# Every second attention unit's scores read by one VectorE instruction over four PSUM banks

### Which function is being tuned?

```python
q = _fq_sym(q, axis=-1)          # 127 steps per row and head
k = _fq_sym(k, axis=-1)
v = _fq_sym(v, axis=2)
attn = jnp.einsum('bhqd,bhkd->bhqk', q, k)      # 16 heads, 2048 x 2048
attn = jax.nn.softmax(attn.astype(jnp.float32), axis=-1)
attn = _fq_unsigned(attn, axis=-1)              # 255 steps, scale is the row's maximum
out = jnp.einsum('bhqk,bhkd->bhqd', attn, v)
```

### Which lines change?

The first 32 units stay in two halves (in other banks: first halves in 0, 1, second halves in 4, 5, and the work of the first layer in 2, 3 and 7). From unit 32 on every even unit is read by one instruction of 2048 columns over four banks, and every odd unit in two halves. In a cycle of four units the whole units lie in banks 0 to 3 and 2 to 5, the odd units' first halves in 4, 5 and 0, 1, and their second halves in 0, 1 and 4, 5. VectorE's order is: whole unit, first half and second half of the next, whole unit, and so on. TensorE writes, at an even unit, the second half of the unit before, then the two banks of the whole unit that are free, then its other two; at an odd unit the first half. A whole unit counts in the semaphores of the second halves (`sb_mm`, `max_b`).

```diff
--- before.py
+++ after.py
@@ -161,7 +161,7 @@
               L0_ffn_gamma, L1_xattn_Wq, L1_xattn_bq, L1_xattn_bp)
         keep["wp"] = keep["ctx"]
         o_all = early[:, :].rearrange("p (t d) -> p t d", t=T)
-        attention_and_experts(nc, whole, tensors, bank, both, keep, qT, o_all, x_kept, L1_xattn_Wp, L1_ffn_gate_up_proj,
+        attention_and_experts(nc, whole, tensors, ps, bank, both, keep, qT, o_all, x_kept, L1_xattn_Wp, L1_ffn_gate_up_proj,
                               L1_ffn_down_proj, out_rows)
 
 
@@ -1482,7 +1482,7 @@
         self.steps(pool, step)
 
 
-def attention_and_experts(nc, whole, tensors, bank, both, keep, qT, o_all, x_kept, wp, gu, dn, out_rows):
+def attention_and_experts(nc, whole, tensors, ps, bank, both, keep, qT, o_all, x_kept, wp, gu, dn, out_rows):
 
 
 
@@ -1499,7 +1499,7 @@
         NS, NP, NW, NV = 4, 4, keep["words"].shape[1], 2
 
         WIDEN_LAG, PV_LAG, OUT_LAG = 5, 8, 10
-        SA, SB, O_BANK = (0, 4), 2, 6
+        A_PEELED, B_PEELED, O_BANK = 0, 4, 6
         q_tile, sq_tile, q_in = keep["q_tile"], keep["sq_tile"], keep["q_in"]
         score = sb("score", [P, NS, ROWS])
         smax = sb("smax", [P, NS, 2])
@@ -1532,8 +1532,8 @@
         qmax, qrec = sb("t_qmax", [P, TPG * NH]), sb("t_qrec", [P, TPG * NH])
         AMAX, CLAMP, REC, SCALE = range(4)
         WQ, WK, WV, WO = range(4)
-        X_BANK, Y_BANK, Z_BANK = 4, 5, 7
-        SINGLE = BODY
+        X_BANK, Y_BANK, Z_BANK = 2, 3, 7
+        WHOLE, FIRST, SECOND = (0, 2), (4, 0), (0, 4)
 
         x_moments, x_step, z_step, q_step, h_step = map(sem, ("x_moments", "x_step", "z_step", "q_step", "h_step"))
         late_mm, late_copied, late_inverse = map(sem, ("late_mm", "late_copied", "late_inverse"))
@@ -1548,9 +1548,19 @@
         def group_rows(g):
             return x_all[:, TPG * g:TPG * g + TPG, :]
 
-        def home(at):
-
-            return SA[0] if at.first() and at.k < SINGLE else SA[at.k % 2]
+        def whole_home(at):
+
+            return WHOLE[at.k // 2 % 2]
+
+        def half_home(at, half):
+
+            if at.first():
+                return (A_PEELED, B_PEELED)[half]
+            return (FIRST, SECOND)[half][at.k // 2 % 2]
+
+        def firsts(at):
+
+            return at.k + 1 if at.first() else BODY + BODY // 2 * (at.i - 1) + (at.k + 1) // 2
 
         block = stack.enter_context(nc.Block())
 
@@ -1578,6 +1588,9 @@
 
             def first(self):
                 return self.peeled and self.i == 0
+
+            def even(self):
+                return self.k % 2 == 0
 
             def slot(self):
                 return self.k % BODY // NH
@@ -1651,11 +1664,11 @@
 
         @block.tensor
         def _(pe):
-            def scores(at, half):
-                for n in range(2):
-                    c = HALF * half + 512 * n
-                    last = pe.matmul(bank((home(at), SB)[half] + n), q_tile[:, at.slot(), at.head() // 2, at.head() % 2, :],
-                                     keep["kT"][:, at.head() // 2, c:c + 512], start=True, stop=True)
+            def scores(at, home, blocks):
+                for n in blocks:
+                    last = pe.matmul(bank(home + n - blocks[0]),
+                                     q_tile[:, at.slot(), at.head() // 2, at.head() % 2, :],
+                                     keep["kT"][:, at.head() // 2, 512 * n:512 * n + 512], start=True, stop=True)
                 return last
 
             def turn32(dst, src):
@@ -1725,22 +1738,45 @@
                     pe.wait_ge(x_step, X2_SEVEN)
                     row_product(bank(Y_BANK), rT, keep["w1q"], k - 29)
 
+            def before_home(at):
+
+                return SECOND[(at.k // 2 + 1) % 2]
+
+            def whole_order(at):
+
+                return ((2, 3), (0, 1)) if at.k // 2 % 2 == 0 else ((0, 1), (2, 3))
+
+            def firsts_before(at):
+
+                return BODY + BODY // 2 * (at.i - 1) + at.k // 2
+
             def step(at):
 
-                if at.exists():
-                    if at.head() == 0:
-                        pe.wait_ge(q_in[at.slot()], 48 * at.i + 48)
-                    if at.first() and 0 < at.k < SINGLE:
+                if at.exists() and at.head() == 0:
+                    pe.wait_ge(q_in[at.slot()], 48 * at.i + 48)
+                v = at.before(1)
+                if at.first():
+                    if at.k:
                         pe.wait_ge(max_a, at.k)
-                    elif at.at_least(2):
-                        pe.wait_ge(max_a, at.unit() - 1)
-                    scores(at, 0).then_inc(sa_mm, 1)
-                if at.first():
+                    scores(at, half_home(at, 0), (0, 1)).then_inc(sa_mm, 1)
                     rest(at.k)
-                v = at.before(1)
-                if v.exists():
-                    pe.wait_ge(max_b, v.unit())
-                    scores(v, 1).then_inc(sb_mm, 1)
+                    if v.exists():
+                        pe.wait_ge(max_b, v.unit())
+                        scores(v, half_home(v, 1), (2, 3)).then_inc(sb_mm, 1)
+                elif at.even():
+
+                    if v.exists():
+                        pe.wait_ge(max_b, at.unit() - 1)
+                        scores(v, before_home(at), (2, 3)).then_inc(sb_mm, 1)
+                    if at.exists():
+                        free, later = whole_order(at)
+                        scores(at, whole_home(at) + free[0], free)
+                        pe.wait_ge(max_a, firsts_before(at))
+                        scores(at, whole_home(at) + later[0], later).then_inc(sb_mm, 1)
+                elif at.exists():
+
+                    pe.wait_ge(max_b, at.unit() - 1)
+                    scores(at, half_home(at, 0), (0, 1)).then_inc(sa_mm, 1)
                 v = at.before(PV_LAG)
                 if v.exists():
                     pe.wait_ge(widened, v.unit() + 1)
@@ -1751,18 +1787,16 @@
                         last = pe.matmul(bank(O_BANK + v.slot())[:, cols], pT[:, v.k % NV, n, :],
                                          keep["v_int"][:, n, cols], start=(n == 0), stop=(n == KB - 1))
                     last.then_inc(pv_mm, 1)
-                if at.first() and at.k == SINGLE - 1:
-                    pe.wait_ge(max_a, SINGLE)
+                if at.first() and at.k == BODY - 1:
                     pe.wait_ge(q_step, Q_INT + Q_OUT)
 
             def meanwhile(k):
                 if k == 0:
                     pe.wait_ge(o_made, E)
-                    pe.wait_ge(max_a, UNITS)
+                    pe.wait_ge(max_a, firsts(At(UNITS // BODY - 1, BODY - 1, True)))
                     experts.first_turned(pe)
                 if k in (1, 3):
                     pe.wait_ge(experts_in, 16 * (2 * E + 1))
-                    pe.wait_ge(max_b, UNITS)
                     experts.first_projected(pe, k // 2)
 
             steps(pe, PV_LAG, step, meanwhile)
@@ -1903,25 +1937,56 @@
                     queries_divided(LAST, 2)
                     query_integers(2)
 
+            def four(home):
+                return ps[:, home:home + 4, :].rearrange("p b r -> p (b r)")
+
+            def room(at):
+
+                dve.wait_ge(exp_made, at.unit() - NS + 1)
+
+            def first_half(at, n_first):
+
+                dve.wait_ge(sa_mm, n_first)
+                if at.at_least(NS):
+                    room(at)
+                n = at.k % NS
+                dve.tensor_scalar(score[:, n, 0:HALF], both(half_home(at, 0)), 1.0, None, ALU.mult, ALU.max,
+                                  accum_out=smax[:, n, 0:1]).then_inc(max_a, 1)
+
+            def second_half(v, home):
+
+                dve.wait_ge(sb_mm, v.unit() + 1)
+                dve.wait_ge(max_a, v.k + 1 if v.first() else firsts_of(v))
+                n = v.k % NS
+                dve.tensor_scalar(score[:, n, HALF:ROWS], both(home), 1.0, smax[:, n, 0:1], ALU.mult, ALU.max,
+                                  accum_out=smax[:, n, 1:2]).then_inc(max_b, 1)
+
+            def firsts_of(v):
+
+                return BODY + BODY // 2 * (v.i - 1) + (v.k + 1) // 2
+
+            def all_scores(at):
+
+                dve.wait_ge(sb_mm, at.unit() + 1)
+                room(at)
+                n = at.k % NS
+                dve.tensor_scalar(score[:, n, :], four(whole_home(at)), 1.0, None, ALU.mult, ALU.max,
+                                  accum_out=smax[:, n, 1:2]).then_inc(max_b, 1)
+
             def step(at):
-                if at.exists():
-
-                    dve.wait_ge(sa_mm, at.unit() + 1)
-                    if at.at_least(NS):
-                        dve.wait_ge(exp_made, at.unit() - NS + 1)
-                    n = at.k % NS
-                    dve.tensor_scalar(score[:, n, 0:HALF], both(home(at)), 1.0, None, ALU.mult, ALU.max,
-                                      accum_out=smax[:, n, 0:1]).then_inc(max_a, 1)
+                v = at.before(1)
                 if at.first():
+                    first_half(at, at.k + 1)
                     rest(at.k)
```

(17 more changed lines are left out.)

### What does the profiler show before the change?

One profiled execution on the slowest core, in us unless ns is written; L12 is line 12 of the kernel. 1 busy time (PEld: TensorE's weight loads), 2 busy tenths in 40 slices (PEclk: granted clock), 3 DMA queues, 4 the chain that ended last, 5 costly groups with the idle time before them and its releaser, 6 DMA issues.

```text
span 1013.5 us, 22141 instructions
## 1 busy us (share of the span) xinstructions
PE 721.3 (71%) x7484; PEld 448.2 (44%) x7573; DVE 881.6 (87%) x1638; ACT 720.4 (71%) x778; POOL 649.7 (64%) x637
## 2 busy tenths in 40 slices
PE   5888889897565666666666666666666666756897
PEld 4677677775322332233233333333323333324797
DVE  2768888889698999899999999999999999996433
ACT  3475555554567767889899899899899889996220
POOL 3323223333145678889889889889889889889100
PEclk9999999998676779688988889888898798799799
DMA  7312343442335649786566566566566565557301
GB/s 265 58 32 50 72 88 83 88 68 40 61 63 84 120 95 200 149 122 121 108 116 123 107 121 120 108 116 123 104 124 117 111 121 113 112 112 132 46 41 42
DMA packets 358536, 103.38 MB, mean 102 GB/s; under 512 B 345670, under 2 KB 356188, under 8 KB 358492
## 3 DMA queue, kind: packets, MB, share of 16 engines
q1 hardware_dynamic: 358288, 102.81, 51.4%
q10 hardware_dynamic: 204, 0.02, 0.0%
HBM read 13.39 MB, written 3.15 MB: 16 GB/s over the span
## 4 chain that ended last, share of the span: by engine, by line
DVE 31%; issue 28%; PE 7%; DMA 3%; POOL 2%; DVEq 1%; ACT 1%; SPq 1%; POOLq 0%; ACTq 0%
DVE s_score L1913 17%; DVE s_score L1923 11%; DMA v1T<-s_prob 3%; PE ps L1332 2%; POOL s_pT L2040 2%; PE ps L1657 1%; PE ps L1291 1%; PE ps L1342 1%; PE ps L1751 1%; ACT s_prob L1985 1%; PE ps L1316 1%; DVE qT L1418 0%; DVE qT L1432 0%; DVEq L1911 0%; SPq L1611 0%
## 5 line engine op out<-in xcount | busy, mean ns | idle before, releaser
L1985 ACT ACTIVATE s_prob<-s_score,s_bias,sq_tile 128x2048 uint8<-128x2048 f32 x256 | 535.9, 2093 | 86.7 <-POOL s_bias L2031 76.0
L1657 PE MATMUL ps<-kT,v1T 128*128 128x512 bf16 x942 | 345.7, 447 | 227.5 <-DVE s_score L1923 199.3
L2040 POOL TENSOR_SCALAR s_pT<-v1T 128x2048 bf16<-128x2048 uint8 x256 | 486.0, 1899 | 24.7 <-DMA v1T<-s_prob 4.4
L1923 DVE TENSOR_SCALAR_CACHE_REDUCE s_score<-ps,s_smax 128x1024 f32<-128x1024 f32 x256 | 327.5, 1279 | 1.4 <-PE ps L1657 1.4
L1913 DVE TENSOR_SCALAR_CACHE_REDUCE s_score<-ps 128x1024 f32<-128x1024 f32 x256 | 312.2, 1220 | 14.3 <-PE ps L1657 7.3
L1657 PEld LDWEIGHTS ps<-kT,v1T 128*128 128x128 bf16 x1024 | 62.6, 99 | 369.0 <-DVE s_score L1923 348.5
L1751 PEld LDWEIGHTS ps<-x_all,s_pT 128*128 128x128 bf16 x4096 | 148.7, 100 | 91.2 <-issue 39.3
L1751 PE MATMUL ps<-x_all,s_pT 128*128 128x16 bf16 x4096 | 145.9, 172 | 6.7 <-POOL s_pT L2040 6.7
L2031 POOL TENSOR_SCALAR s_bias<-s_smax,sq_tile 128x1 f32<-128x1 f32 x256 | 67.7, 265 | 81.8 <-DVE s_score L1923 33.2
L1169 POOL TENSOR_SCALAR f_k<-f_k 128x512 bf16<-128x512 f32 x8 | 4.9, 618 | 75.9 <-DVE f_k L1046 75.9
L1985 ACT ACTIVATION_READ_ACCUMULATOR s_prob<-s_score,s_bias,sq_tile 128x1 f32 x256 | 47.8, 187 | 0.0
(11 more groups left out here) (204 smaller groups left out, 924.3 us busy)
## 6 DMA issues: line engine op xcount, KB each, us to landing
v1T<-qT SPq DMA_DIRECT2D x32, 128.0 KB, 2.8
v1T<-s_prob SPq DMA_TRANSPOSE x256, 3.1
ctx<-in_ctx SPq DMA_DIRECT2D x8, 256.0 KB, 3.2
qT<-in_L_ffn_w SPq DMA_DIRECT2D x2, 1024.0 KB, 6.8
late<-in_L_ffn_gate_up_proj SPq DMA_DIRECT2D x4, 512.0 KB, 5.9
out<-qT SPq DMA_DIRECT2D x4, 512.0 KB, 2.7
x_all<-in_x SPq DMA_DIRECT2D x1, 1792.0 KB, 12.3
x_kept<-x_all SPq DMA_DIRECT2D x4, 256.0 KB, 2.5
```

What stands on the lines that cost most here:

```text
L1657: last = pe.matmul(bank((home(at), SB)[half] + n), q_tile[:, at.slot(), at.head() // 2, at.head() % 2, :], keep["kT"][:, at.head() // 2, c ...
L1923: dve.tensor_scalar(score[:, n, HALF:ROWS], both(SB), 1.0, smax[:, n, 0:1], ALU.mult, ALU.max, accum_out=smax[:, n, 1:2]).then_inc(max_b, 1)
L1985: act.activation(prob[:, at.k % NP, :], score[:, n, :], ACT.Exp, bias=bias[:, n:n + 1], scale=sq_tile[:, at.slot(), 0, at.head():at.head() ...
L2040: pool.tensor_scalar(pT[:, v.k % NV, :, :].rearrange("p (w j) q -> p w j q", j=2), words[:, v.k % NW, :].bitcast(U8).rearrange("p (w q j) ...
```

### How fast was the old version?

| what | value |
|---|---|
| time, median of 3 runs | 1021.68 us (1019.55 to 1022.5) |
| time of the profiled execution | 1015.24 us |
| its span in the profile | 1013.5 us |
| busy over the span: PE, DVE, ACT, POOL | 71%, 87%, 71%, 64% |
| 700 to 800 us: busy PE, DVE, ACT, POOL | 66.8, 99.6, 90.4, 89.4 us |
| 700 to 800 us: mean granted clock of TensorE | 0.86 of full speed |
| ScalarE's exponential, mean, and its accumulator read | 2.09 us and 0.19 us |
| VectorE's accumulator read behind each half | 0.08 us |
| GpSimd's gaps near 702 us: widening to bias, bias to widening | 0.10 us and 0.08 us |

### What did the forecast say?

From unit 32 on the attention was taken as bound by VectorE, busy 99.5 us of each 100. The sum was 16 - 1 - 7 = 8 us less, giving 1013.5 us, range 1004 to 1026.

### Did it help?

New time over old: 1.0069, so slower.

Measured: 1027.39 us (median of 9 runs, 1023.72 to 1032.5) against 1021.08 us before (9 runs, 1019.55 to 1022.5). The ratio is 1.0069, 95% interval 1.0047 to 1.0091: the kernel became slower by 0.7%. The profiled execution has a span of 1025.7 us.

The account below looks back on a forecast made before the run.

Parts of the forecast that it names:

- the joined read: On VectorE from unit 32 on: reading every second unit at once saves 0.14 us per two units, 16 us over 112 pairs.
- TensorE's burst: Six banks between two VectorE reads: at half clock about 0.4 us stall in a quarter of 112 pairs, 7 us taken.
- The discount for short spells: In TensorE's half-clock stalls of VectorE: up to 12 us was taken as 7 us because the spells are short.
- The rival named in the forecast: On TensorE: denser bursts keep half clock half of the time, stalls cost 24 us, time 1031 us; slower given 0.23.
- GpSimd's limit: GpSimd's work in the attention: two units cannot go much under 4.68 us, VectorE would need 4.65; takes back 1 us.

### Why was the prediction wrong?

The forecast was 8 us less, by joining two reads (16 us), less 1 us for GpSimd and 7 us for TensorE at its half clock. The time rose by 6 us. The step that failed is a term that the forecast put at nothing: it priced an odd unit in the new order as in the old one, 1.14 us from the first half to the next read and 1.21 us from the second, with no wait between them.

**The main cause: the new order puts the two halves of an odd unit next to each other on VectorE, and the second half, which starts from the first half's maximum, waits for it to end.** Before, two halves of other units stood between them, and a half started 0.08 us ahead of its predecessor's end. Now it starts 0.13 us behind it: 1.36 us from start to start instead of 1.14. Over 112 pairs (each a whole unit and an odd one) that is 24 us, more than the 16 us of the joined read. The trace of before could not show this wait, but the diff could: the wait on `max_a` was for an instruction three back on VectorE and is now for the one directly ahead. With this wait cut, the second half starting from the older maximum of the unit before, the changed kernel took 1012.86 us in place of 1027.39, a ratio of 0.9916 (0.9887 to 0.9945) to the kernel before: it is slower with the wait and faster without. That 1012.86 us is so near the forecast of 1013.5 is in part luck, since in its trace the whole units still lose 17 us behind the second halves, not 7. With only such a wait added to the kernel before, for a result that was not read, the interval went from 1.14 to 1.35 us and the time from 1020.23 to 1060.15 us.

**The joined read saved what was forecast.** A whole unit takes 2.21 us to the next start (2.29 us busy), against 2.35 us for two halves: 0.14 us times 112, 16 us.

**TensorE's burst was right in its mechanism and half in its size.** The forecast said that six banks between two reads would stall VectorE by about 0.4 us per pair at the half clock, in a quarter of the pairs, up to 12 us, and took 7 us because the spells of half clock are short. Its own terms, 2.6 us of matmuls in 2.35 us, give 0.25 us and not 0.4. In the trace of after, 35 of the 112 whole units were made at a granted clock of 0.50 to 0.55, and these started 1.56 us (median) behind the second half ahead of them; the 56 made at full clock started 1.21 us behind it, with no stall. So a stall was 0.35 us. In all the whole units lost 14 us, of which one wait for ScalarE was 1.2. With the wait of the second half cut, the whole units made at 0.50 to 0.55 started 1.71 us (median) behind, 0.50 us late: the wait that the forecast had missed also gave TensorE time. With half of the columns of each score matmul left out, at a clock of 0.50 all through, the stalls went and the time fell from 1027.39 to 1016.18 us. The discount for short spells was not to be made: of the 56 bursts that met the half clock, 35 lay in it wholly or nearly so.

**The sum.** From unit 32 on: 16 us less for the joined read, 24 us more for the wait, 14 us more for TensorE. About 11 us came back: the 14 divisions at the ends of tiles fill part of the wait (0.51 instead of about 0.72 us added each, 3 us), and the kernel before had three long waits for ScalarE near 400 us (4 us) and many small stalls (another 4 us), of which little is left after. That leaves 11 us for the stretch in the two profiled executions, of 12.2 us between their spans; the medians of nine runs differ by 6.3 us. When TensorE has slack, the changed kernel and the one before, both with half of the columns, took 1016.18 and 1017.62 us, and no difference is resolved. So the loss took both: without the wait the changed kernel was faster than the one before, and without TensorE's stalls it was level with it. The wait is the larger of the two: cutting it took 14.5 us off, while slack for TensorE took 11.2 us off the changed kernel and 2.6 off the one before.

**The rival named in the forecast** (TensorE at the half clock half of the time, 1031 us) came near the time by another road: the mean clock between 500 and 900 us went from 0.87 only to 0.83.

**GpSimd's limit** of 4.68 us for two units was not reached in the changed kernel, whose pairs took 4.78 us. With the wait cut most pairs ran at 4.57 us and four in a row came to 4.59 us each, but no eight in a row to less than 4.70, with the divisions and TensorE's stalls among them; whether GpSimd would hold back a longer stretch stays open.

On waits between VectorE instructions: the Trainium skill, VectorE: DVE Perf Modes, "Two Vector instructions with no wait between them", says that an instruction that its rule holds starts only when every earlier one has finished; "The DRAIN you can't avoid" on the same page says that one that is not held starts earlier. The trace agrees, with 1.14 us from start to start behind an instruction of 1.22 us. That second section of the Trainium skill also reports that eight copies took equally long with a semaphore after each and with one at the end. Here a wait on the instruction directly ahead, added to the kernel before, cost 0.21 us each time, and for such a wait the measurement decides.

### What carries over to other kernels?

When a change reorders instructions on the engine that sets the pace, list for each instruction what it waits for and how far back on its own engine that stands: an instruction that waits for its direct predecessor pays here 0.21 us, and the old order had hidden it by setting other units' work between. A fused instruction saves one start; count the starts that the new order exposes against it. And price a burst on a second engine at each of its clocks, without a discount that no row supports.

### What did the hardware show?

- On VectorE a read of 1024 columns that waits for nothing recent starts 0.08 us ahead of its predecessor's end, where the accumulator's read begins; one that waits for its predecessor starts 0.13 us behind the end (1.35 us from start to start instead of 1.14), whether it reads the result or not (in the kernel before with the wait added it does not).
- TensorE's granted clock was 0.50 all through 500 to 900 us when each score matmul made 256 columns, in both orders, against 0.87 before and 0.83 after with 512. Less work on TensorE, a lower clock, and yet a time that was not longer:

```profile
500.00:900.00 400.00, 255.23 (x3318) 169.62 (x3319) 389.74 (x519) 362.04 (x333) 357.88 (x333) 0.50 0.60 116
```

This is the changed kernel with 256 columns: PE, the first number behind the length, is busy for 255 us, the clock (behind the five engines) is 0.50, and VectorE is busy for 390 of 400 us. The same window of the kernel before with 256 columns, and of the kernels before and after with 512:

```profile
500.00:900.00 400.00, 244.41 (x3352) 143.81 (x3351) 398.57 (x689) 365.36 (x335) 361.31 (x335) 0.50 0.60 117
500.00:900.00 400.00, 266.95 (x3260) 123.98 (x3309) 398.48 (x685) 362.57 (x332) 358.46 (x333) 0.87 0.60 116
500.00:900.00 400.00, 274.58 (x3190) 146.78 (x3240) 383.72 (x507) 354.19 (x325) 351.14 (x324) 0.83 0.59 113
```
